# Joined edge pipeline: address tables read eight entries at a time, and the short products of the edge maxima set between a step's two scores

## The chip, the cores and the metric

The kernel runs on one core of one Trainium2 chip. The metric is the device time of one execution in microseconds (us). Three runs of the kernel before gave 5714.72, 5715.69 and 5716.29 us; the median is 5715.69 us.

## What is computed

Two graph layers on one graph of 12500 nodes and 200000 edges, sorted by target node. The first is an attention layer with four heads, the second a mean over neighbours.

```
h = relu(layernorm(x));  x_l = h @ W_l + b_l;  x_r = h @ W_r + b_r
m = leaky_relu(x_l[src] + x_r[dst] + edge_attr @ W_e, 0.2)      # edges and self loops
alpha = sum over features of m * att                             # one per edge and head
ex = exp(alpha - segment_max(alpha, dst)[dst])
out = segment_sum(x_l[src] * ex / (segment_sum(ex, dst)[dst] + 1e-16), dst).mean(heads) + bias
x = x + relu(batchnorm(out));  h = relu(layernorm(x))
x = x + segment_mean(h[src], dst) @ w_l.T + h @ w_r.T + b
```

## The kernel before

Edges are cut into 1664 slots of at most 128 edges (NS), each slot lying in one block of 128 target nodes. The program has three stages.

*Preparation.* VectorE (V) works out the tables of the slots (which block, which bank of PSUM, which first edge); SyncE (S) writes them one after the other to DRAM (`tabD`, `bankD`, `needD`), where they are turned, and reads them back into rows of `sm`: `bT` is the block of each slot, `banks_of[0]` the PSUM address of its sums, `banks_of[1]` the PSUM address where its inputs are turned. SyncE's queue then carries the normalised rows (`hD`), the relative targets (`relD`, `relF`) and the keys (`keyD`). ScalarE (A) reads the keys back at its step `KEYS` of a loop over node blocks; VectorE makes flags of them (L412) and in the same loop stores the `x_r` products of all 98 blocks (L497). `SOURCES` is the step at which ScalarE takes up the table of source nodes.

*Joined edge pipeline*, the place of the change. It goes in steps p of two slots each. Each engine has its own code for "first" (32 steps), a hardware loop over "all" (25 turns of 32 steps) and "last" (27 steps). TensorE (P), in `products()`, does in step p, in this order: the sums of step p-27 (L735), the turning of the two slots of p (L700), short products for the maxima of a group of 16 steps (`maxima(p)`: L741 at p%16 = 2, L744 and L745 at 3, L748 and L749 at 5, L752 at 6, L756 at 10), the score of slot 0 of step p-1 (L717, L718), `addresses(p+1)`, and the score of slot 1. ScalarE, in `copies()`, copies the turned slots (L806, L807) and the finished sums out of PSUM (L809, L811); TensorE's next sums wait for the second of these through the flow `fl`. VectorE, in `scores()`, weighs and adds up the scores (L893, L921), makes one-hots (L902, L609), scaled rows (L913) and the scans of the maxima (L850 to L863). GpSimd gathers source rows (L668); SyncE loads edge rows, and once in 16 steps the flags (L643 to L646), and only behind these tells TensorE, through `hc`, that the next slots are there.

A `Table` keeps 16 registers of an engine. When a slot in a new group of 16 is asked for, it loads the registers of that group by one instruction from the row in `sm` (L593); the address is then worked out by register instructions. All this is done by the engine's sequencer, in program order with the matmuls that it issues. `bT` gives a block number, which `score` multiplies by 264 and adds an offset to, just ahead of each score (L713). At each new part of the code ("first", each turn of the loop, "last") the group is unknown and is loaded again: six, four and two entries. There also stand some 19 waits that set the flows' semaphores back (`close`).

*The rest*: self loops, normalisation and the second layer, whose length GpSimd's 1564 gathers set (L1495). The change does not touch it.

Of the kernel before, what the change touches and what calls it, by code (L numbers as in the profile page):

```python
# [4 lines left out]
NB = 98  # L5
NP = NB * 128
NT = 1563
NS = 1664
G = 128
# [3 lines left out]
MC = H * WC  # L13
# [4 lines left out]
XO = 6634  # L18
LAG = 27
NG2 = NS // 32  # L20
KEYS, FLAGS, SOURCES = 14, 18, 6


def build(nc, x, src_t, dst_t, dfirst, ea, w_l, b_l, w_r, b_r, w_e, rep, bias, v_l, v_r, cst, trow, out):
# [5 lines left out]
    ds = bass.ds  # L30
    V, A, P, Q, S = nc.vector, nc.scalar, nc.tensor, nc.gpsimd, nc.sync

    def sb(name, shape, dt=f32):
        return nc.alloc_sbuf_tensor(name, shape, dt).ap()

    def dram(name, shape, dt=f32):
        return nc.dram_tensor(name, shape, dt, kind="Internal").ap()
# [32 lines left out]
    alq = sb("alq", [128, 2, 64])  # L70
    lmS = sb("lmS", [128, 4, 64])
    sm = sb("sm", [128, 17, NB])
    bT, *banks_of = (sm.rearrange("p k b -> p (k b)")[32 * t:32 * t + 1, 0:NS].bitcast(i32) for t in range(3))
    sc2 = sb("sc2", [128, 5])
    ini, fmin = sc2[:, 0:1], sc2[:, 3:5]
    rc = sb("rc", [128, NB])
# [9 lines left out]
    relF = dram("relF", [128, NS + 32])  # L86
    relD = dram("relD", [NHALF + 1, 16 * 128], bf16)
    tabD = dram("tabD", [2, NS], i32)
    bankD = dram("bankD", [3, NS + 1], i32)
    tab3D = dram("tab3D", [3, NS], i32)  # L90
    NQ1 = NS // 4
    needD = dram("needD", [1, NQ1], i32)
# [5 lines left out]
    class Tick:  # L98


        def __init__(self, name):
            self.s, self.n = nc.alloc_semaphore(name), 0
# [47 lines left out]
    def dma(eng, o, i, t):  # L150
        t.on(eng.dma_start(o, i), 16)

    def v(ins):

        sv.on(ins)
        sv.wait(V)
# [14 lines left out]
    dG, dB, dM, dSr = dsem(), dsem(), dsem(), dsem()  # L171
# [56 lines left out]
                                 ALU.is_le, ALU.mult, accum_out=cnt[:, k:k + 1]))  # L228
    v(V.tensor_tensor(cnt, cnt, below, ALU.add))
    tI, tI3, slot = sb("tI", [128, 3, 13], i32), sb("tI3", [128, 13], i32), sm[:, 6, 0:13]  # L230
    tI4, tI5 = sb("tI4", [128, 2, 13], i32), sb("tI5", [1, 2], i32)
    v(V.tensor_copy(tI[:, 0, :], cnt))
    sv.wait(Q)
    dI = tab(2).bitcast(i32).rearrange("p (k e) -> p k e", e=128)
# [31 lines left out]
    for t in range(2):  # L266
        v(V.tensor_scalar(over3, third, 2.0 - t, -3.0, ALU.is_ge, ALU.mult))
        v(V.tensor_tensor(over3, over3, third, ALU.add))
        v(V.tensor_scalar(over3, over3, 512.0, 2944.0 + 512.0 * t, ALU.mult, ALU.add))
        v(V.tensor_copy(tI4[:, t, :], over3))  # L270
    v(V.memset(over3[0:1, 0:1], 2432.0))
    v(V.memset(over3[0:1, 1:2], 2944.0))
    v(V.tensor_copy(tI5, over3[0:1, 0:2]))
# [6 lines left out]
    with nc.allow_non_contiguous_dma(reason="three small tables, once"):  # L280
        for r in range(2):
            dma(S, tabD[r, :].rearrange("(k p) -> p k", p=128), tI[:, 1 + r, :], dB)
        dma(S, bankD[0, 0:NS].rearrange("(k p) -> p k", p=128), tI3, dB)
        for t in range(2):
            dma(S, bankD[1 + t, 1:NS + 1].rearrange("(k p) -> p k", p=128), tI4[:, t, :], dB)
            dma(S, bankD[1 + t, 0:1].rearrange("(a b) -> a b", a=1), tI5[:, t:t + 1], dB)
        dma(S, needD[0, 0:NQ1].rearrange("(k p) -> p k", p=32), tN[3:128:4, :], dB)

    halves = slice(0, NB // 2), slice(NB // 2, NB)
# [92 lines left out]
    dB.wait(S)  # L382
    dma(S, bT, tabD[0:1, :], dB)
    dma(S, banks_of[0], bankD[0:1, 0:NS], dB)
    with nc.allow_non_contiguous_dma(reason="each second entry of two small tables"):
        for t in range(2):
            dma(S, banks_of[1][:, t:NS:2], bankD[1 + t:2 + t, 0:NS:2], dB)
# [112 lines left out]
    sv.wait(P)  # L500
    dH.wait(Q, S)
    dSt.wait(S)
    dFl.wait(S)
    dM.wait(S)


    def sems(name, n):
# [59 lines left out]
    def active(p, mode, lag):  # L567

        return p >= lag if mode == "first" else p < lag if mode == "last" else True
# [8 lines left out]
    class Table:  # L578
# [1 line left out]

        made = {}

        def __init__(self, eng, tab, i, name, top, span=G, some=16):
            self.eng, self.tab, self.i, self.top, self.span, self.some = eng, tab, i, top, span, some
            if name not in self.made:
                self.made[name] = [eng.alloc_register(f"{name}{j}") for j in range(16)]
            self.regs, self.group = self.made[name], None

        def __call__(self, j):
            if j // self.some != self.group:  # L590
# [5 lines left out]
    def ahead(eng, ap):  # L596

        eng.lower_ap(ap)
        return ap
# [3 lines left out]
    def load_rel_turned(unit, slot):  # L603
        S.dma_start(rB[:, slot, :, :].rearrange("p s e -> p (s e)"),
                    relD8[unit, :].rearrange("a c -> (a c)").partition_broadcast(128)).then_inc(mb[slot].s, 16)
# [3 lines left out]
        return V.tensor_scalar(ohT[:, k % 2, :, :], rB[:, (k // 2) % 2, 4 * (k % 2):4 * (k % 2) + 4, :], pidx, None, ALU.is_equal)  # L609

    relD8 = relD.rearrange("a (b c) -> (a b) c", c=8 * 128)
    load_rel_turned(ds(0, 1), 0)
    for h in range(4):
        S.dma_start(mS[:, h, :], srcD[:, 16 * h:16 * h + 16]).then_inc(ix[h].s, 16)
    v(V.memset(cL[:, 128:132], BIGNEG))
    v(V.memset(cR[:, 124:128], BIGNEG))
    v(V.memset(ex9[:, :, :, 8:9], 1.0))
# [7 lines left out]
    def loads():  # L625

        with S.Fori(0, NS // 64) as i:
            et = Table(S, tabD[1:2, :], i, "e", NT * 128 - 128, 64)
            for k in range(16):
                zs.take(S)  # L630
                for j in range(4 * k, 4 * k + 4):
                    S.dma_start(Z(j)[:, 64:128], ea[ds(et(j), 128), :]).then_inc(es[k % 8].s, 16)
                if k % 2 == 0:
                    u = (k // 2 + 1) % 2
                    mf[u].take(S)
                    load_rel_turned(ds(i * 8 + k // 2 + 1, 1), u)
                if k % 4 == 2:
                    mrf.take(S)
                    S.dma_start(mR[:, k // 4, :], relF[:, ds(i * 64 + 16 * (k // 4), 16)]).then_inc(mr[k // 4].s, 16)
                if k % 8 == 6:  # L640
                    g, o = k // 8, 32 * (k // 8)
                    s2f.take(S)
                    S.dma_start(FLG[:, g, :], flagD[ds(i * 64 + o, 32), :].unsqueeze(1).to_broadcast([32, 4, 129])).then_inc(gl[g].s, 16)  # L643
                    S.dma_start(FS[:, g, :], flagT[:, ds(i * 64 + o, 32)]).then_inc(gl[g].s, 16)
                    for t in range(2):
                        S.dma_start(FM[:, g, t, :], fminD[t:t + 1, ds(i * 64 + o, 32)]).then_inc(gl[g].s, 16)  # L646
                if k % 4 == 0:
                    take1(S, go.s)
                S.wait_ge(g1[k], 64)
                S.sem_inc(hc.s, 1)  # L650
                if k % 4 == 3:
                    S.sem_inc(told.s, 1)
                    S.dma_start(mS[:, k // 4, :], srcD[:, ds(i * 64 + 4 * k + 52, 16)]).then_inc(ix[k // 4].s, 16)
            close(zs, mrf, s2f, *mf)
# [23 lines left out]
    def products():  # L678

        def some(i, mode, steps):  # L680
            block = Table(P, bT, i, "pb", NB - 1, 64)
            bank, turns = Table(P, banks_of[0], i, "sl", 3072, 64), Table(P, banks_of[1], i, "gt", 3456, 64)
            to, at = {}, {}

            def addresses(p):

                if active(p, mode, LAG):
                    at[p] = [ahead(P, SUMP[:, ds(bank(2 * (p - LAG) + t), AC)]) for t in range(2)]
                if active(p, mode, 0):
                    to[p] = [ahead(P, ap) for ap in turned_to(turns, p, mode)]  # L690
                elif p < steps:
                    to[p] = [ahead(P, SUMP[:, ds(turns(2 * (min(p, LAG - 2) - LAG + 1) + t), 1)]) for t in range(2)]
# [17 lines left out]

            def score(p, t):
                j = 2 * p + t
                xr = ahead(P, BIG[:, ds(block(j) * MC + XO, MC)])  # L713
                if j % 4 == 0:
                    oh_rdy.take(P)
                m = PS[:, 2 * (p % 2) + t, 0:MC]
                P.matmul(m, zo1[:, p % 2, 128 * t:128 * t + 128], Wz, start=True, stop=False)  # L717
                ins = P.matmul(m, ohT[:, (j // 4) % 2, j % 4, :], xr, start=False, stop=True)  # L718
                if t == 1:
                    ins.then_inc(m_rdy.s, 1)  # L720

# [38 lines left out]
            for p in range(steps):  # L760
                scored = active(p, mode, 1)
                if scored:
                    zo_rdy.take(P)
                if active(p, mode, LAG):
                    sums(p)
                if active(p, mode, 0):
                    turn(p)
                else:
                    forget(p)
                if scored:  # L770
                    free1.take(P)
                elif mode == "last" and p == 2:
                    free1.take(P, 2)
                if active(p, mode, 16):
                    maxima(p)
                if scored:
                    score(p - 1, 0)
                addresses(p + 1)
                if scored:
                    score(p - 1, 1)  # L780
            close(*(f for f in (hc, *es, free1, zo_rdy, oh_rdy, fl, x_rdy, px_rdy, o2_rdy, rs, s2b, fr) if f.n))
# [3 lines left out]
    def copies():  # L785

        def some(i, mode, steps):
            block, bank = Table(A, bT, i, "ab", NB - 1, 64), Table(A, banks_of[0], i, "ak", 3072, 64)
            turns = Table(A, banks_of[1], i, "an", 3456, 64)
            for p in range(steps):  # L790
                main, s3 = active(p, mode, 0), active(p, mode, LAG)
                if p % 2 == 1 and active(p, mode, 25):
# [838 lines left out]
```

## Time and profile before

| | |
|---|---|
| median of three runs | 5715.69 us |
| the profiled execution | 5709.44 us, its span 5708.1 us |
| preparation | up to 149.7 us |
| joined pipeline | 149.7 to some 3420 us |
| mean granted clock of TensorE | 0.80 of full speed |

Times in the rows below are microseconds from the span's start, and durations in microseconds, unless a column says ns. "Issue" is a wait for which the profile shows no other engine: here TensorE's own sequencer.

### The profile page before, as it was taken

What the parts mean: (1) busy time and instruction counts of PE and PEld (TensorE: products, weight loads), DVE (VectorE), ACT (ScalarE), POOL (GpSimd) and SP (SyncE); (2) the same over time, 40 slices, a digit from 0 to 9 for tenths busy, and PEclk for the clock granted to TensorE, in tenths of its full rate; (3) what the DMA queues carried; (4) which work ended last, traced back from release to release, by engine and by line L of the source; (5) the groups of instructions that cost most, each with busy time, mean ns of one, the idle gap of its engine ahead of it and who ended that gap; (6) DMA issues with size and microseconds to landing.
All of it is one profiled execution on the core that took longest, in us unless ns stands there. A gap on an engine that the chain in (4) does not pass through costs nothing. (4 is left out here: it accounts for less than half of the span.)

```text
span 5708.1 us, 75071 instructions
## 1 busy us (share of the span) xinstructions
PE 3731.7 (65%) x17303; PEld 2757.3 (48%) x17304; DVE 2783.0 (49%) x5085; ACT 1834.3 (32%) x6626; POOL 3187.0 (56%) x3281
## 2 busy tenths in 40 slices
PE   4999999999999999999999978531112212112121
PEld 3777777777777777777777746420000000000000
DVE  7666666666666666666666638731111111111112
ACT  2355454455554555554455444410000000000000
POOL 3655555555555555555555500057777777777777
PEclk9999999999999999999999968765555555555555
DMA  8222222222222222222222201141111111111112
GB/s 108 62 57 52 54 53 53 56 52 54 56 53 53 52 56 54 53 55 54 53 53 57 53 13 39 44 61 40 40 40 40 40 40 40 40 40 40 40 40 60
DMA packets 532967, 284.57 MB, mean 50 GB/s; under 512 B 434923, under 2 KB 453125, under 8 KB 532667
## 3 DMA queue, kind: packets, MB, share of 16 engines
q0 software_dynamic: 104800, 134.17, 12.5%
q1 hardware_dynamic: 402862, 137.72, 10.6%
q10 hardware_dynamic: 25005, 10.02, 1.1%
q14 instruction: 275, 2.25, 0.1%
q8 instruction: 25, 0.41, 0.0%
HBM read 264.71 MB, written 16.05 MB: 49 GB/s over the span
## 5 line engine op out<-in xcount | busy, mean ns | idle before, releaser
L1495 POOL DMA_INDIRECT BR<-g2D,mS x1564 | 1482.2, 948 | 705.6 <-issue 694.4
L1522 PE MATMUL PS<-BR,ZR 128*128 x1664 | 391.0, 339 | 1555.4 <-SPq L1472 1516.5
L668 POOL DMA_INDIRECT ZR<-hD,mS x832 | 828.9, 996 | 889.2 <-PEq L730 625.5
L668 POOL DMA_INDIRECT AL<-hD,mS x832 | 829.4, 997 | 686.1 <-PEq L730 439.8
L735 PE MATMUL PS<-BR,AL 128*128 128x329 f32 x3328 | 1119.1, 459 | 114.2 <-issue 76.8
L893 DVE SCALAR_TENSOR_TENSOR PS<-PS,a 128x528 f32<-128x528 f32 x832 | 595.1, 715 | 1055.4 <-PE PS L718 1055.4
L717 PE MATMUL PS<-Wz,AL 128*128 128x264 f32 x3328 | 1052.7, 398 | 78.4 <-issue 78.3
L1537 DVE TENSOR_TENSOR ZR<-PS,ZR 128x512 bf16<-128x512 f32 x416 | 287.0, 691 | 1613.9 <-PE PS L1522 1613.5
L1522 PEld LDWEIGHTS PS<-BR,ZR 128*128 128x128 bf16 x1664 | 173.0, 104 | 1773.2 <-SPq L1472 1563.9
L718 PE MATMUL PS<-BR,AL 128*128 x3328 | 1016.0, 387 | 0.0
L735 PEld LDWEIGHTS PS<-BR,AL 128*128 128x128 f32 x3328 | 624.4, 195 | 376.8 <-issue 153.6
L806 ACT COPY AL<-PS 128x128 f32 (+1 forms) x832 | 221.5, 266 | 1580.0 <-PE PS L700 1511.2
L718 PEld LDWEIGHTS PS<-BR,AL 128*128 128x128 f32 x3328 | 634.3, 191 | 112.4
L717 PEld LDWEIGHTS PS<-Wz,AL 128*128 128x128 f32 x3328 | 564.3, 192 | 184.7 <-issue 130.9
L1553 ACT ACTIVATE BR<-PS,rc 128x192 f32<-128x192 f32 x96 | 35.1, 417 | 1904.5 <-PE PS L1522 1731.3
L921 DVE TENSOR_REDUCE BR<-PS 128x8 f32<-128x528 f32 x832 | 579.5, 696 | 0.3
L809 ACT COPY BR<-PS x832 | 375.4, 451 | 61.3 <-PE PS L706 61.3
L811 ACT COPY BR<-PS x832 | 361.2, 434 | 26.3
L700 PEld LDWEIGHTS PS<-C,ZR 128*128 128x128 f32 x1664 | 261.1, 199 | 83.7 <-issue 14.9
L902 DVE TENSOR_TENSOR AL<-C,mR 128x512 f32<-128x512 f32 x416 | 282.9, 680 | 16.4 <-PE PS L706 16.4
L700 PEld LDWEIGHTS PS<-C,AL 128*128 128x128 f32 x1664 | 249.3, 190 | 72.7 <-SPq L650 4.7
L700 PE MATMUL PS<-C,ZR 128*128 128x128 f32 x1664 | 263.7, 283 | 4.5 <-issue 2.1
(298 smaller groups left out, 3669.6 us busy)
## 6 DMA issues: line engine op xcount, KB each, us to landing
BR<-relD SPq DMA_DIRECT2D x209, 256.0 KB
ZR<-ea SPq DMA_DIRECT2D x832, 32.0 KB
AL<-ea SPq DMA_DIRECT2D x832, 32.0 KB
BR<-g2D,mS POOLq DMA_INDIRECT x1564, 2.5
ZR<-hD,mS POOLq DMA_INDIRECT x832, 2.4
AL<-hD,mS POOLq DMA_INDIRECT x832, 2.5
AL<-hD SPq DMA_DIRECT2D x28, 224.0 KB, 2.7
BR<-flagD SPq DMA_DIRECT2D x52, 64.5 KB
```

The costliest lines, as they stand in the source:

```text
L668: Q.indirect_dma_start(Z(j)[:, 0:64], None, hD, bass.IndirectOffsetOnAxis(mS[:, j // 16, j % 16:j % 16 + 1], 0)).then_inc(g1[k], 16)
L700: ins = P.matmul(to[p][t], Z(j), ident, start=True, stop=True, skip_group_check=True)
L717: P.matmul(m, zo1[:, p % 2, 128 * t:128 * t + 128], Wz, start=True, stop=False)
L718: ins = P.matmul(m, ohT[:, (j // 4) % 2, j % 4, :], xr, start=False, stop=True)
L735: P.matmul(at[p][t], oh2[:, k % 2, (j + t) % 4, :], R2[:, k % 2, (j + t) % 4, :], start=False, stop=False, skip_group_check=True)
L809: A.copy(to[0], frm[0]).then_inc(aw.s, 1)
L811: A.copy(to[1], frm[1]).then_inc(fl.s, 1)
L893: V.scalar_tensor_tensor(m, m, 0.0, bc(a8.unsqueeze(1), [128, 2, MC]), ALU.max, ALU.mult).then_inc(wt_rdy.s, 1)
L921: V.tensor_reduce(alq2[:, (p // 16) % 2, 8 * (p % 16):8 * (p % 16) + 8].rearrange("p (s h) -> p s h", h=H), m.rearrange("p s (h c) -> p s ...
L1495: Q.indirect_dma_start(ring3[:, j * 192:j * 192 + 192], None, g2D, bass.IndirectOffsetOnAxis(mS[:, (j // 16) % 4, j % 16:j % 16 + 1], 0)). ...
L1522: ins = P.matmul(sums, oh3[:, (j // 4) % ONES, j % 4, :], rows, start=False, stop=False, skip_group_check=True)
L1537: V.tensor_tensor(oh3[:, q % ONES, :, :], bc(iota_ps.unsqueeze(1), [128, 4, 128]), bc(rel3[:, ds(i * 64 + 4 * q, 4)].unsqueeze(2), [128, 4 ...
```

## The change

Four things. The tables of TensorE and ScalarE in the pipeline are loaded eight entries at a time (into the same 16 registers), and at the start of a loop turn and of "last" the group is taken as known, so that the load there falls away. A new table, `banks_of[2]`, holds for each slot the address of its block's `x_r` itself; it takes one more write of 1664 entries to DRAM and one more read. TensorE's addresses of a step are all worked out in `addresses`, and its order in a step becomes: sums, turning, score of slot 0, addresses, maxima, score of slot 1. And at the start of the pipeline SyncE no longer waits for the flags, and loads the source table before it waits for the relative targets; `SOURCES` goes from 6 to 2.

```diff
-KEYS, FLAGS, SOURCES = 14, 18, 6
+KEYS, FLAGS, SOURCES = 14, 18, 2
...
+    v(V.tensor_scalar(over3, bcl, float(MC), float(XO), ALU.mult, ALU.add))
+    v(V.tensor_copy(tI4[:, 2, :], over3))
...
             dma(S, bankD[1 + t, 0:1].rearrange("(a b) -> a b", a=1), tI5[:, t:t + 1], dB)
+        dma(S, bankD[3, 0:NS].rearrange("(k p) -> p k", p=128), tI4[:, 2, :], dB)
         dma(S, needD[0, 0:NQ1].rearrange("(k p) -> p k", p=32), tN[3:128:4, :], dB)
...
     dma(S, banks_of[0], bankD[0:1, 0:NS], dB)
+    dma(S, banks_of[2], bankD[3:4, 0:NS], dB)
...
     dSt.wait(S)
-    dFl.wait(S)
-    dM.wait(S)
...
-        def __init__(self, eng, tab, i, name, top, span=G, some=16):
+        def __init__(self, eng, tab, i, name, top, span=G, some=16, there=None):
...
-            self.regs, self.group = self.made[name], None
+            self.regs, self.group = self.made[name], there
...
-    load_rel_turned(ds(0, 1), 0)
     for h in range(4):
         S.dma_start(mS[:, h, :], srcD[:, 16 * h:16 * h + 16]).then_inc(ix[h].s, 16)
+    dM.wait(S)
+    load_rel_turned(ds(0, 1), 0)
...
                     s2f.take(S)
+                    dFl.wait(S)
...
-            block = Table(P, bT, i, "pb", NB - 1, 64)
-            bank, turns = Table(P, banks_of[0], i, "sl", 3072, 64), Table(P, banks_of[1], i, "gt", 3456, 64)
-            to, at = {}, {}
+            known = mode != "first"
+            node = Table(P, banks_of[2], i, "pb", XO + (NB - 1) * MC, 64, 8, -1 if known else None)
+            bank = Table(P, banks_of[0], i, "sl", 3072, 64, 8, -2 * LAG // 8 if known else None)
+            turns = Table(P, banks_of[1], i, "gt", 3456, 64, 8, (2 - 2 * LAG) // 8 if known else None)
+            to, at, xr = {}, {}, {}
...
+                if active(p, mode, 1):
+                    xr[p] = [ahead(P, BIG[:, ds(node(2 * p - 2 + t), MC)]) for t in range(2)]
...
-                xr = ahead(P, BIG[:, ds(block(j) * MC + XO, MC)])
...
-                ins = P.matmul(m, ohT[:, (j // 4) % 2, j % 4, :], xr, start=False, stop=True)
+                ins = P.matmul(m, ohT[:, (j // 4) % 2, j % 4, :], xr[p + 1][t], start=False, stop=True)
...
+                if scored:
+                    score(p - 1, 0)
+                addresses(p + 1)
                 if active(p, mode, 16):
                     maxima(p)
                 if scored:
-                    score(p - 1, 0)
-                addresses(p + 1)
-                if scored:
                     score(p - 1, 1)
...
-            block, bank = Table(A, bT, i, "ab", NB - 1, 64), Table(A, banks_of[0], i, "ak", 3072, 64)
-            turns = Table(A, banks_of[1], i, "an", 3456, 64)
+            known = mode != "first"
+            block = Table(A, bT, i, "ab", NB - 1, 64, 8, -2 * LAG // 8 if known else None)
+            bank = Table(A, banks_of[0], i, "ak", 3072, 64, 8, -2 * LAG // 8 if known else None)
+            turns = Table(A, banks_of[1], i, "an", 3456, 64, 8, (2 - 2 * LAG) // 8 if known else None)
```

## Rows read from the trace of the kernel before

**Rows 1.** The page, part 1: busy time, share of the span, instructions.
```profile
PE 3731.7 (65%) x17303; PEld 2757.3 (48%) x17304; DVE 2783.0 (49%) x5085; ACT 1834.3 (32%) x6626; POOL 3187.0 (56%) x3281
```

**Rows 2.** Waits of TensorE, 400 to 3000 us: waited for, total, times, longest.
```profile
PE PS L717 <- issue: 65.9, 84, 0.8
PE PS L735 <- issue: 62.4, 27, 2.9
```

**Rows 3.** Timeline of TensorE, a bare step and p%8 = 1: start, duration, work, [idle].
```profile
1413.24 1.27 PE L735 MATMUL PS<-BR,AL 128*128 128x329 f32 x4
...
1415.69 0.61 PE L717 MATMUL PS<-Wz,AL 128*128 128x264 f32 x2
...
1416.58 1.27 PE L735 MATMUL PS<-BR,AL 128*128 128x329 f32 x4
...
1419.98 0.71 PE L717 MATMUL PS<-Wz,AL 128*128 128x264 f32 x2 [0.80 <-issue]
...
1420.97 0.44 PE L735 MATMUL PS<-BR,AL 128*128 128x329 f32 x1
```

**Rows 4.** Timeline of TensorE, L735 at p%32 = 27, first and last of 25.
```profile
344.91 1.37 PE L735 MATMUL PS<-BR,AL 128*128 128x329 f32 x4
...
3300.62 1.37 PE L735 MATMUL PS<-BR,AL 128*128 128x329 f32 x4
```

**Rows 5.** Timeline of TensorE, p%16 = 3 to 6.
```profile
1424.42 1.27 PE L735 MATMUL PS<-BR,AL 128*128 128x329 f32 x4
1425.53 0.61 PE L700 MATMUL PS<-C,AL 128*128 128x128 f32 x4
1426.25 0.38 PE L744 MATMUL PS<-C,BR 128*1 128x128 f32 x2
...
1428.67 1.27 PE L735 MATMUL PS<-BR,AL 128*128 128x329 f32 x4
...
1432.25 1.35 PE L735 MATMUL PS<-BR,AL 128*128 128x329 f32 x4
...
1436.39 1.27 PE L735 MATMUL PS<-BR,AL 128*128 128x329 f32 x4
...
1438.54 0.30 PE L752 MATMUL PS<-C,BR 128*128 128x128 f32 x1 [0.44 <-DVE BR L863]
...
1440.57 0.71 PE L735 MATMUL PS<-BR,AL 128*128 128x329 f32 x2
```

**Rows 6.** Timeline of TensorE, from one turn of the loop to the next.
```profile
1471.81 0.61 PE L718 MATMUL PS<-BR,AL 128*128 x2
1475.25 2.53 PE L735 MATMUL PS<-BR,AL 128*128 128x329 f32 x4 [2.83 <-issue]
...
1480.27 1.27 PE L735 MATMUL PS<-BR,AL 128*128 128x329 f32 x4
```

**Rows 7.** Stretches: from:to, length, busy by engine (instructions), granted clock, DMA, GB/s.
```profile
124.95:130.00 5.05, 3.79 (x20) 3.08 (x19) 3.06 (x8) 1.23 (x5) 0.00 (x0) 1.00 1.07 288
178.10:184.30 6.20, 4.17 (x17) 3.58 (x18) 2.07 (x4) 0.43 (x2) 4.67 (x6) 0.77 0.43 103
1475.10:1478.50 3.40, 3.25 (x9) 2.44 (x10) 0.00 (x0) 0.00 (x0) 0.00 (x0) 0.50 0.26 59
```

**Rows 8.** Timelines of VectorE and TensorE, p = 9 of "first" (one long load).
```profile
169.47 0.71 DVE L921 TENSOR_REDUCE BR<-PS 128x8 f32<-128x528 f32 x1
171.52 0.71 PE L717 MATMUL PS<-Wz,AL 128*128 128x264 f32 x2 [0.17 <-issue]
```

**Rows 9.** Timeline of ScalarE at p%16 = 3.
```profile
1424.29 1.06 ACT L795 ACTIVATE BR<-AL,BR 128x64 f32<-128x64 f32 x4
1426.48 0.27 ACT L806 COPY AL<-PS 128x128 f32 x1 [1.13 <-PE PS L700]
```

**Rows 10.** Timelines of SyncE's queue and of ScalarE in the preparation.
```profile
27.59 22.53 SPq L151 DMA_DIRECT2D bankD<-tI  x5
...
97.92 0.43 ACT L481 COPY BR<-PS 128x128 f32<-128x128 f32 x2 [5.54 <-DMA relF<-BR]
```

More of the change, by code:

```diff
@@ L72, in build @@
     sm = sb("sm", [128, 17, NB])
-    bT, *banks_of = (sm.rearrange("p k b -> p (k b)")[32 * t:32 * t + 1, 0:NS].bitcast(i32) for t in range(3))
+    bT, *banks_of = (sm.rearrange("p k b -> p (k b)")[32 * t:32 * t + 1, 0:NS].bitcast(i32) for t in range(4))
     sc2 = sb("sc2", [128, 5])
@@ L88, in build @@
     tabD = dram("tabD", [2, NS], i32)
-    bankD = dram("bankD", [3, NS + 1], i32)
+    bankD = dram("bankD", [4, NS + 1], i32)
     tab3D = dram("tab3D", [3, NS], i32)
@@ L230, in build @@
     tI, tI3, slot = sb("tI", [128, 3, 13], i32), sb("tI3", [128, 13], i32), sm[:, 6, 0:13]
-    tI4, tI5 = sb("tI4", [128, 2, 13], i32), sb("tI5", [1, 2], i32)
+    tI4, tI5 = sb("tI4", [128, 3, 13], i32), sb("tI5", [1, 2], i32)
     v(V.tensor_copy(tI[:, 0, :], cnt))
@@ L773, in some @@
                     free1.take(P, 2)
-                if active(p, mode, 16):
-                    maxima(p)
                 if scored:
@@ L778, in some @@
                 addresses(p + 1)
+                if active(p, mode, 16):
+                    maxima(p)
                 if scored:
```

## The prediction

> **What bounds the kernel now.** I read the page's first part, then TensorE's waits over the long middle stretch, then its timeline step by step. The page has no engine busy above 65% of the span [rows 1], but it mixes two stages: the second layer is paced by gathers and is not touched, the joined pipeline is paced by TensorE. There a step in which nothing stands in the way takes 3.34 us from one L735 to the next (1413.24 to 1416.58), matmul behind matmul [rows 3]. Thirty-two of these are 106.8 us. A turn of the loop takes 123.1 us: (3300.62 - 344.91) / 24 [rows 4]. The 16.3 us between are not matmul flow, and the timeline shows where they lie:
>
> - p%8 = 1, four times a turn: 1420.97 - 1416.58 = 4.39 us, of which TensorE is idle 0.80 us ahead of slot 1's L717, for its own sequencer [rows 3]; 84 such waits in 21 turns [rows 2]. Each costs 1.05 us, 4.2 a turn. Two loads of 16 entries stand in that step: the blocks' ahead of slot 0's score, the turning addresses' behind it.
> - p%16 = 3, 4, 5, 6: 4.25, 3.58, 4.14 and 4.18 us, differences of L735 starts [rows 5]. That is 2.79 over four bare steps, 5.6 a turn.
> - The change of turn: from the last L718 to the second L735 8.46 us, where 0.45 + 3.34 would do: 4.7 us too much. TensorE is idle 2.83 us, and then its sums take 2.53 us and not 1.27 [rows 6], as the granted clock is 0.50, which is 1.2 GHz and not 2.4 [rows 7].
> - The rest, 1.8 a turn, lies at p%16 = 2, 10 and 11. I leave it as it is.
>
> **The loads.** From the start of a step's sums to slot 1's first matmul a bare step takes 1415.69 - 1413.24 = 2.45 us, all of it matmuls, so the sequencer needs no more than that; at p%8 = 1 it took 1419.98 - 1416.58 = 3.40 [rows 3]. Two long loads with a little register work cost at least 0.95, so one at least 0.45. From above: in step 9 of "first" the score's buffer came free at 170.18, with VectorE's L921, and the score started at 171.52 [rows 8]; in these 1.3 us stood one long load and two pieces of register work. I take 0.9 for the load, nearer to that row as it has the least beside it, and 3.40 - 1.8 = 1.6 for the rest of the sequencer's work. A short load is not in the trace: 0.45 if it goes by entries, 0.9 if the price is fixed. After the change no step of TensorE has more than one, nodes at p%4 = 0, turning at 1, banks at 2: 1.6 + 0.45 to 0.9 = 2.05 to 2.5 us, covered by the 2.45 of matmuls; the multiplication by 264 is gone too. I take no stall. It saves 1.05 at 4 x 25 places in the loop and once in "first": 101 x 1.05 = 106 us. There are now 24 loaded steps in 32. If the price is fixed and the long load were cheaper than I take it (L), a loaded step would show 3.40 - 2L + L - 2.45 = 0.95 - L, at most 0.5 us.
>
> ScalarE has two loads in one step, at p%8 = 3, behind L795: 2.19 us from there to L806 [rows 9], while the turned slots were there at 1425.53 + 0.61 = 1426.14 [rows 5], so it is up to 0.3 late. Short loads come in pairs at each p%4 = 3: at half price in time, at full price up to 0.3 late also in steps 7 and 15, whose next sums wait for ScalarE through `fl`.
>
> The Trainium skill, "TensorE: Matmul & The Clock Gate" (the section on the array's architecture), gives TensorE's queue 64 places. A step here issues 32 instructions, a weight load for each of 16 matmuls, so by that rule two steps of work could lie ahead, every load would be covered, and this term would be nought. The rows do not agree: 0.80 us idle in each eighth step, as a step's sums wait for ScalarE's copy of the step before and the lead starts anew there.
>
> **The short products.** They stand behind the turning, and a wait for VectorE there stops what is behind. At p%16 = 3 the turning leaves TensorE free 0.45 behind its start, at 1425.98, and L744 starts at 1426.25; at 6, free at 1436.39 + 1.11 + 0.45 = 1437.95, L752 starts at 1438.54, waiting for L863 [rows 5]. After the change slot 0's score, 0.89 us of matmuls, goes first and covers both waits, and its longer last pass hides more of the first short weight load. Gains: 0.35 at 3, 0.65 at 6, 0.10 at 5; the products' own time stays. At 2, 4 and 10 I take nothing. Sum 1.10 per group of 16 steps, 52 groups: 57 us. Nothing that VectorE waits for comes later: each short product still precedes the slot 1 score whose end starts VectorE's step. Lower end nought: VectorE's own chain may be what is late next.
>
> **The change of turn.** In its idle time lie some 19 waits, register work, and two loads (six and four entries). The loads go, 0.9 to 1.8 us. I take 1.4, which leaves 1.4 us idle. Does the clock still fall? It fell after 2.83 us of idling, and after some 2.0 (6.20 - 4.17, clock 0.77 over the stretch), not after 1.3 (5.05 - 3.79, clock 1.00) [rows 6, 7]. After 1.4 I take it to hold, which gives 1.26 for the sums and some 0.3 for the turning. Less 0.1 for the third address pair: 2.9 a change, 26 changes, 75 us. Ends: 1 and 4 us each.
>
> **What it costs.** The new table is one more large write on SyncE's queue: the five there, three of them large, took 22.53, at most 7.5 for each large one, and later ScalarE stands 5.54 us for `relF`, which comes through the same queue [rows 10]. Nothing absorbs that; the source table's earlier start hides nothing that is waited for, as the pipeline starts when VectorE has stored the last block. I take 6 us, bounds 0 and 8. SyncE's new wait in the loop is satisfied; 19 waits fit into 2.83 us [rows 6], so it is 0 to 0.15; I take 0.06, 52 times: 3 us.
>
> **Sum.** 106 + 57 + 75 - 6 - 3 = 229 us. The profiled execution took 5709.4 us: 5709.4 - 229 = 5480. The median lies 6.3 us above it: 5487 us.
>
> **The rivals.**
> A. The short load costs as much as the long one and is a little exposed, on TensorE and in ScalarE's pairs. For it: TensorE's lead at a step's start is small. Against: the step behind the stalled one (1424.42 - 1420.97 = 3.45) holds a long load and shows no idle time [rows 3, 5], though its lead is longer. At 0.15 us per loaded step, 24 x 26 x 0.15 = 94 back: 5581.
> B. The 1.4 us idle still brings the half clock: 1.65 x 26 = 43 back, 5530. For it: 2.0 did, and nothing between is in the trace. [...]
> C. Moving the short products does nothing, VectorE being late in their place, so that part of the change doesn't do what it says: 57 back, 5544.
> D. Slower: the short load has a fixed price and the sequencer's other work is long, so that each of the 24 loads a turn ends behind slot 0's score. It decides from 229 / (24 x 26) = 0.37 us exposed, that is L at 0.58 or less; at its bound of 0.5, 5487 + 312 = 5799. Against: the 1.3 us of rows 8 leave 0.7 for two pieces of register work then.
>
> **How the numbers follow.** Forecast 0.57 (own range 5440 to 5525, from 2 to 4 us a change of turn and 0 to 8 in the preparation), A 0.15, B 0.14, C 0.08, D 0.04, no difference 0.02. The range 5435 to 5580 leaves out D, no difference, half of A and some of the forecast's edges. A measurement of this kernel tells 0.2% (11 us) from no change: faster 0.94, within it 0.02, slower 0.04.
>
> **What would show it.** No issue wait at L717; p%8 = 1 at 3.34 us; L752 without a wait; p%16 = 3 at 3.9 and 6 at 3.5; some 1.4 us idle at the change of turn and then L735 at 1.27; the first L700 6 us later. A shows as short issue waits at p%4 = 0, 1, 2; B as L735 at 2.53; C as new waits of TensorE for VectorE. The forecast is wrong if a turn does not fall from 123.1 to near 114.

## The result, and the profile after

The changed kernel takes 5490.39 us, the median of four runs (5487.16 to 5493.62), against 5715.2 us (5710.64 to 5716.29) for the kernel before, measured beside it: a ratio of 0.9608, 95% interval 0.9591 to 0.9625. The forecast was 5487. The profiled execution has a span of 5487.4 us against 5708.1.

First the engines' busy time, of the page of the changed kernel:

```profile
PE 3661.0 (67%) x17303; PEld 2693.4 (49%) x17304; DVE 2788.4 (51%) x5087; ACT 1834.6 (33%) x6626; POOL 3179.3 (58%) x3281
```

TensorE has the same 17303 matmuls and is 70.7 us less busy than in [rows 1], though no matmul is gone. Most of that is the half clock at the change of turn, which is gone (below): by [rows 7], 3.40 us at half clock, it costs some 1.7 us in each of 26 changes, an estimate. The other 150 us of the 220.7 by which the span is shorter are idle time that went. TensorE's waits from 400 to 3000 us (waited for, total, times, longest):

```profile
PE PS L742 <- ACT BR L820: 16.3, 19, 1.1
PE PS L742 <- issue: 14.4, 27, 0.6
```

The row of the second score, 65.9 us in 84 waits in [rows 2], has no successor; its line is L724 now. The sums (L742, before L735) still wait for the sequencer once a turn, 0.6 us at most and not 2.9. They wait for ScalarE's copy 16.3 us in all, 19 times, where the kernel before had 3.8 us in 3 waits.

TensorE's timeline of the changed kernel (start, duration, work, idle time before it): the first and the last row are the sums at p%32 = 27 of the code for "first" and of the last turn, 25 turns apart; between them stand a step p%8 = 1 (1450.85 to 1454.18), the steps p%16 = 3 to 6 (from 1457.63), and a change of turn (from 1503.54).

```profile
228.96 1.38 PE L742 MATMUL PS<-BR,AL 128*128 128x329 f32 x4
...
1450.85 1.27 PE L742 MATMUL PS<-BR,AL 128*128 128x329 f32 x4
...
1453.30 0.61 PE L724 MATMUL PS<-Wz,AL 128*128 128x264 f32 x2
...
1454.18 1.27 PE L742 MATMUL PS<-BR,AL 128*128 128x329 f32 x4
...
1457.63 1.27 PE L742 MATMUL PS<-BR,AL 128*128 128x329 f32 x4
...
1460.17 0.38 PE L751 MATMUL PS<-C,BR 128*1 128x128 f32 x2
...
1461.69 1.27 PE L742 MATMUL PS<-BR,AL 128*128 128x329 f32 x4
...
1465.27 1.35 PE L742 MATMUL PS<-BR,AL 128*128 128x329 f32 x4
...
1469.41 1.27 PE L742 MATMUL PS<-BR,AL 128*128 128x329 f32 x4
...
1471.86 0.27 PE L759 MATMUL PS<-C,BR 128*128 128x128 f32 x1
...
1472.86 1.27 PE L742 MATMUL PS<-BR,AL 128*128 128x329 f32 x4
...
1503.54 0.61 PE L725 MATMUL PS<-BR,AL 128*128 x2
1504.66 1.35 PE L742 MATMUL PS<-BR,AL 128*128 128x329 f32 x4 [0.51 <-issue]
...
1509.05 1.35 PE L742 MATMUL PS<-BR,AL 128*128 128x329 f32 x4 [0.81 <-ACT BR L820]
...
3089.64 1.37 PE L742 MATMUL PS<-BR,AL 128*128 128x329 f32 x4
```

A turn takes (3089.64 - 228.96) / 25 = 114.4 us, 8.7 less than by [rows 4] (the table below has it from a shorter stretch, 114.5). The p%8 = 1 step takes 1454.18 - 1450.85 = 3.33 us, 4.39 in [rows 3]. The steps p%16 = 3 to 6 take 4.06, 3.58, 4.14 and 3.45 us, where [rows 5] gave 4.25, 3.58, 4.14 and 4.18; L759 (before L752) has no wait. At the change of turn 0.51 us is left of the 2.83 idle of [rows 6], and the sums behind it take 1.35 us and not 2.53. The stretch there shows a granted clock of 1.00, the full 2.4 GHz, where [rows 7] had 0.50 (from:to, length, busy by engine with instructions, granted clock, DMA share, GB/s):

```profile
1504.50:1508.00 3.50, 3.34 (x16) 2.64 (x16) 1.88 (x3) 0.44 (x3) 0.94 (x1) 1.00 0.62 136
```

Averaged over each profile from 330 to 3120 us, a step taken from the start of its sums to that of the next:

| us per turn | before | after | less |
|---|---|---|---|
| four steps p%8 = 1, over 3.34 each | 4.2 | 0.1 | 4.2 |
| p%16 = 3 and 6, twice | 16.9 | 15.0 | 1.8 |
| change of turn, steps 31 and 0 | 11.7 | 8.4 | 3.3 |
| p%32 = 12 and 28 | 6.7 | 7.4 | -0.7 |
| whole turn | 123.1 | 114.5 | 8.6 |

The row with the minus is new. TensorE's weight loads in step 28 of the changed kernel show it:

```profile
1491.46 0.52 PEld L708 LDWEIGHTS PS<-C,AL 128*128 128x128 f32 x4 [0.57 <-SPq L654]
1492.99 0.30 PEld L724 LDWEIGHTS PS<-Wz,AL 128*128 128x128 f32 x2 [0.34 <-issue]
```

The turning waits for SyncE's word (`hc`, L654), and slot 1's score behind it then waits for TensorE's own sequencer.

Starts and ends. From the first turning to the last sums the pipeline takes 3266.4 us before and 3037.1 after, 229.3 less. The first turning comes 11.2 us later (160.85 against 149.69), and what follows the pipeline is 2.5 us shorter. As the experiments below show, the 3037.1 repeats to 0.6 us and the 11.2 doesn't repeat.

### The profile page after: what moved, and what is told of

The parts are those of the page before. It is cut to its first block and busy times, and to the rows that moved or that the text cites. A ratio compares the mean times of both kernels' runs of the same rounds, so it can differ in the third digit from the quotient of the medians.

```text
span 5487.4 us, 75475 instructions
## 1 busy us (share of the span) xinstructions
PE 3661.0 (67%) x17303; PEld 2693.4 (49%) x17304; DVE 2788.4 (51%) x5087; ACT 1834.6 (33%) x6626; POOL 3179.3 (58%) x3281
## 5 line engine op out<-in xcount | busy, mean ns | idle before, releaser
L742 PE MATMUL PS<-BR,AL 128*128 128x329 f32 x3328 | 1094.1, 451 | 63.2 <-ACT BR L820 41.8
L724 PE MATMUL PS<-Wz,AL 128*128 128x264 f32 x3328 | 1035.2, 392 | 0.0
L742 PEld LDWEIGHTS PS<-BR,AL 128*128 128x128 f32 x3328 | 614.1, 192 | 323.6 <-issue 100.0
L725 PEld LDWEIGHTS PS<-BR,AL 128*128 128x128 f32 x3328 | 631.3, 190 | 109.5
L724 PEld LDWEIGHTS PS<-Wz,AL 128*128 128x128 f32 x3328 | 542.9, 190 | 74.8 <-issue 28.7
L708 PEld LDWEIGHTS PS<-C,ZR 128*128 128x128 f32 x1664 | 247.6, 190 | 79.5 <-SPq L654 5.8
L708 PE MATMUL PS<-C,AL 128*128 128x128 f32 x1664 | 254.8, 275 | 1.4
```

The lines of the kernel that those rows point to most:

```text
L708: ins = P.matmul(to[p][t], Z(j), ident, start=True, stop=True, skip_group_check=True)
L725: ins = P.matmul(m, ohT[:, (j // 4) % 2, j % 4, :], xr[p + 1][t], start=False, stop=True)
L742: P.matmul(at[p][t], oh2[:, k % 2, (j + t) % 4, :], R2[:, k % 2, (j + t) % 4, :], start=False, stop=False, skip_group_check=True)
```

## The experiments

Each kernel was timed in rounds with the kernel before on the same chip. There are three sets, four kernels each, in which the kernel before took 5713.0, 5713.7 and 5703.1 us; so ratios are compared across sets, and times within one (or between the first two sets and the changed kernel, whose kernel before lay within 2.2 us of theirs). "Pipe" is the profiled time from the first turning to the last sums, "turn" the time from the first sums to those 25 turns later, by 25.

| kernel | median us | ratio to before, 95% interval | pipe us | turn us |
|---|---|---|---|---|
| before | 5715.2 | 1 | 3266.4 | 123.1 |
| changed | 5490.4 | 0.9608 (0.9591 to 0.9625) | 3037.1 | 114.4 |
| e1_order_back | 5572.0 | 0.9749 (0.9733 to 0.9765) | 3113.0 | 117.2 |
| e2_sixteen | 5494.8 | 0.9619 (0.9603 to 0.9635) | 3031.0 | 113.9 |
| e3_reload | 5627.9 | 0.9846 (0.983 to 0.9863) | 3170.3 | 119.5 |
| e4_before_eight | 5652.1 | 0.9891 (0.9874 to 0.9907) | 3198.2 | 120.5 |
| e5_before_order | 5658.6 | 0.9904 (0.9888 to 0.9921) | 3221.9 | 121.4 |
| e6_four | 5506.5 | 0.9638 (0.9622 to 0.9654) | 3062.6 | 115.3 |
| e7_wait_ahead | 5471.3 | 0.9577 (0.9561 to 0.9593) | 3020.2 | 113.6 |
| e10_flags_behind | 5463.9 | 0.9562 (0.9546 to 0.9578) | 3014.6 | 113.4 |
| e12_scalar_reload | 5609.3 | 0.9835 (0.982 to 0.985) | 3168.7 | 119.6 |
| e8_node_late | 5479.2 | 0.9604 (0.9591 to 0.9617) | 3037.7 | 114.3 |
| e9_sources6 | 5480.1 | 0.9605 (0.9592 to 0.9618) | 3037.4 | 114.3 |
| e11_best | 5454.5 | 0.956 (0.9547 to 0.9573) | 3013.2 | 113.4 |

### The order of the short products

e1, in the changed kernel:

```diff
+                if active(p, mode, 16):
+                    maxima(p)
                 if scored:
                     score(p - 1, 0)
                 addresses(p + 1)
-                if active(p, mode, 16):
-                    maxima(p)
```

> The changed kernel with the short products of the maxima put back ahead of slot 0's score; all else as changed. Theory (the waits for VectorE's scans were covered by slot 0's score): p%16 = 3 goes from 4.06 to 4.25 us, p%16 = 6 from 3.45 to 4.18, 5 stays at 4.14, so 0.92 us per group of 16 steps, 52 groups, 48 us: 5538 us. Rival C (the order does nothing, VectorE would be late in turn): 5490 us, the steps unchanged.

It took 82 us more than the changed kernel, where 48 was expected. TensorE's waits name the two halves:

```profile
PE PS L759 <- DVE BR L872: 19.4, 44, 0.4
...
PE PS L724 <- issue: 14.4, 44, 0.4
```

The first is the wait for VectorE at p%16 = 6, back as in [rows 5]. The second is new to both kernels: in that step (p%4 = 2) an eight-entry load of the bank table stands behind the late short product, and the step takes 4.67 us where before had 4.18: 0.49 in each of 52 groups, 25 us. e5 makes the same edit alone in the kernel before, the other way round.

> The kernel before with only the order changed: score of slot 0, addresses, then the maxima (tables of 16, loads at the change of turn as before). Theory: the new order alone takes away what the trace of after lacks at p%16 = 3 and 6, 4.25 - 4.06 = 0.19 and 4.18 - 3.45 = 0.73 us, 0.92 in each of 52 groups: 48 us off 5713, 5665 us, steps p%8 = 1 still at 4.39 and the turn at 121.3. Rival C (the short products are late for VectorE's sake and the gain of the changed kernel in these steps came with its loads): 5713. Rival: the order is worth in this kernel what putting it back costs in the changed one (82 us): 5631.

Its pipe is 44.5 us shorter, its median 55 us (interval 45 to 64), and p%16 = 3 and 6 take 4.06 and 3.45 us as in the changed kernel. So the order is worth 0.92 us per group, 48 us, by itself, and rival C fell; of the rest of e1's 82, 25 us are a cost that the short tables would have had without the new order, and the last 9 are not placed.

### The length of a load

e2 sets the tables of the changed kernel to 16 entries again (in a step there is still one load at most), e4 sets those of the kernel before to 8 (two still fall in one step), e6 those of the changed kernel to 4.

```diff
-            bank = Table(P, banks_of[0], i, "sl", 3072, 64, 8, -2 * LAG // 8 if known else None)
+            bank = Table(P, banks_of[0], i, "sl", 3072, 64, 16, -2 * LAG // 16 if known else None)
```

So for all six tables of e2; the other two kernels have the same edit with 8 and 4.

> The changed kernel with TensorE's and ScalarE's tables loaded 16 entries at a time again, groups still known at the start of a turn, nodes, order and all else as changed. Theory 1 (a load has a fixed price near 1 us whatever its length; what cost 1.05 us was two in one step): no step longer than with eight, the time within 5 us of 5490, rather below it as half the loads are gone. Theory 2 (the price goes by entries): one long load per step, 0.9 us against 0.45, still just under the cover, but steps 12 and 28, which have no lead, would be 0.4 longer each: 5490 + 20 = 5510. Theory 3 (length is what counted): p%8 = 1, 2 and 0 show 0.5 to 1 us again, 5560 to 5600.

> The kernel before with nothing changed but the tables of the pipeline loaded eight entries at a time (two short loads now stand in one step at each p%4 = 1, and a turn begins with loads as before). Theory 1 (fixed price near 1 us): the stall of 1.05 us stands at eight steps of a turn and not at four, 4.2 us a turn, 105 us more: 5820 us. Theory 2 (by entries): two short loads cost what one long did, no stall at L717, 105 us less: 5610 us.

> The changed kernel with tables of four entries, so that the bank table and the turning table are both loaded in each even step, twice as many loads in all; ScalarE's turning table is loaded again at a change of turn. Theory 1, the price of a load goes by its entries and two short ones are covered: within 15 us of the changed kernel, 5490 to 5505 (some 15 for ScalarE's load at the change of turn). Theory 2, each load has a fixed price of 0.9 us whatever its length: two in one step stall it by 1.05 us as at p%8 = 1 before, 16 steps in 32: 26 x 16 x 1.05 = 437, 5927 us.

e2 is the changed kernel within 5 us: with one load in a step its length is hidden. That was the result of the first theory, of a fixed price, but it doesn't speak for it. The second theory had steps 12 and 28 longer by the long load, and with groups of 16 no load falls in those two. e4 gained 61 us where a fixed price would have lost 105 and a price by entries alone should have gained 105. The p%8 = 1 steps fell to about 3.37 us with two short loads in them, and p%16 = 6 rose from 4.18 to 4.83, for the reason seen in e1, which takes 34 us of the gain back. Its waits are:

```profile
PE PS L752 <- DVE BR L863: 19.0, 43, 0.4
PE PS L717 <- issue: 16.3, 43, 0.4
```

e6 came out at 5506.5, at the upper edge of its first theory and 420 us from the second. (Two tables are loaded in each even step, as its expectation says, but they are the node and the bank table; the turning one falls in odd steps.) The even steps in general stay at 3.34 us. So a load has a price that goes mostly by its entries, and rival D is gone.

The steps 12 and 28, in which the turning has waited for SyncE and the sequencer has no lead, give a size. Without a load in it (e2) step 12 takes 3.34 us; with one eight-entry load 3.52, with two four-entry loads 3.75. If the rest of the price goes by entries, two loads of four against one of eight differ by one fixed part alone: 0.2 us (0.23 in step 12, 0.26 in step 28). And two loads of 16 against two of 8 gained 4.39 - 3.37 = 1.0 us in e4, so eight entries cost at least 0.5. These are estimates: at least 0.7 us for a short load, 1.2 for a long one, and so at most 3.40 - 2.4 = 1.0 for the sequencer's other work up to slot 1's first score. I had taken 0.9 for the long one and 1.6 for the rest.

### The change of turn

e3 takes the group as unknown at each turn, on TensorE and on ScalarE; e12 on ScalarE alone.

```diff
-            known = mode != "first"
+            known = False
```

> The changed kernel with no group taken as known, so that each turn begins with loads again (TensorE 2, 6 and 4 entries, ScalarE 6, 6 and 4); all else as changed. Theory 1 (fixed price near 1 us a load): idle at the change of turn from 0.5 back to 2.8 to 3.6 us, the granted clock falls to 0.5 in each turn again, 3.3 to 4.3 us a turn over 26 changes: 5575 to 5600 us. Theory 2 (price by entries, 0.06 us each): idle 1.2 us, clock stays at full, 5490 + 20 = 5510 us. Rival (the half clock hung on something else than the idle time): idle up, but L742 stays at 1.27 us: 5555.

> The changed kernel with ScalarE's three tables loaded again at each change of turn, TensorE's taken as known. It splits what the reload on both engines costs (e3_reload, 138 us over the changed kernel, 5.1 a turn). Theory: TensorE's own three loads cost it, as the idle time there has no releaser on another engine; ScalarE, already some 1 us late with p%32 = 0, adds at most 1 us a turn: 5490 to 5516. Rival: ScalarE's late copies hold TensorE's sums: 5600 or more, with waits of L742 for ScalarE.

Both theories missed in size: e3 came out 28 us above its highest figure, and in e12 the rival held. e3 costs 138 us over the changed kernel, 5.1 a turn by the steps 31 and 0, which is more than the whole change had won there, as it has three loads on TensorE ahead of the first sums (before had two). In its timeline the sums wait for their own sequencer and then run at half clock (granted 0.50):

```profile
373.35 2.53 PE L742 MATMUL PS<-BR,AL 128*128 128x329 f32 x4 [4.04 <-issue]
```

That is 1.2 us for the third load (4.04 against 2.83 in [rows 6]) and 1.16 for each of the two that the change took away ((2.83 - 0.51) / 2). I had put them at 0.7. But e12 costs the same as e3, with TensorE's loads gone: its pipe is 3168.7, the other's 3170.3. The timelines of e12, first ScalarE's and then TensorE's, show why (TensorE's first row is the last score of the step before):

```profile
352.35 0.43 ACT L820 COPY BR<-PS  x1
360.34 0.27 ACT L815 COPY AL<-PS 128x128 f32 x1 [7.56 <-issue]
...
361.15 0.43 ACT L820 COPY BR<-PS  x1
```

```profile
356.81 0.61 PE L725 MATMUL PS<-BR,AL 128*128 x2
361.83 2.12 PE L742 MATMUL PS<-BR,AL 128*128 128x329 f32 x4 [4.41 <-ACT BR L820]
```

ScalarE stands 7.56 us between two turns, all of it in its own sequencer; in the changed kernel the same place reads

```profile
1507.56 0.27 ACT L815 COPY AL<-PS 128x128 f32 x1 [3.92 <-issue]
```

Three loads are 3.6 us, again 1.2 each. The second sums of a turn wait for that copy, and behind 4.41 us of idling they run mostly at half clock (2.12 us and not 1.35; in 17 of 24 turns 2.5). Step 0 is 3.5 us longer than in the changed kernel, and step 1, with the slow clock, 1.75. The two engines change turns beside each other: ScalarE's reloads alone cost the 5 us, and TensorE's on top of them nothing. So the gain needed ScalarE's to be taken away. What TensorE's alone would cost was not run; 3.5 us of idling and the half clock behind it, as e3 shows them, would come to much the same. I had worked this term out on TensorE alone, though the trace of the kernel before shows that ScalarE's own sequencer was what ended last in some turns (waits from 400 to 3000 us, about 7.6 us each):

```profile
ACT AL L806 <- issue: 53.4, 7, 7.8
```

What is left of this term is ScalarE's 3.9 us of waits and register work, which makes the 0.81 us wait of the second sums.

Why a load costs 1.2 us there, with six, four or two entries, where in mid turn eight cost some 0.7, stays open: at a change of turn the registers are used at once, and the runs don't separate that from anything else that is peculiar to the place. e6 has a load near it. With groups of four TensorE loads its turning table in step 31, the last of a turn, for step 0 of the next (with groups of eight it does so in step 29), and the idle time ahead of the first sums is 1.1 to 1.3 us in all 25 turns, 0.7 more than in the changed kernel:

```profile
1508.95 1.35 PE L742 MATMUL PS<-BR,AL 128*128 128x329 f32 x4 [1.26 <-issue]
```

This load stands ahead of the change and not in it, and it costs 0.7 and not 1.2. The clock stays at full behind that idle time (1.35 us, granted 1.00 from 400 to 3000 us).

### The stall at steps 12 and 28

e7 waits once, ahead of the loop; e10 leaves the wait and moves the flag loads.

```diff
+    dFl.wait(S)
...
                     s2f.take(S)
-                    dFl.wait(S)
```

> The changed kernel with SyncE's wait for the flag writes (dFl) once ahead of its loop of loads and not in it. Theory: the stall of 0.50 us at p%32 = 28 and 0.18 at 12 is not the new wait, but that SyncE tells TensorE of the next slots only behind six issues of loads: 5490, steps 28 and 12 as in the changed kernel. Rival, the new wait costs what the stall is (0.3 us each time): 52 x 0.33 = 17 off, 5473, and p%32 = 28 at 3.34.

```diff
+                if k % 4 == 0:
+                    take1(S, go.s)
+                S.wait_ge(g1[k], 64)
+                S.sem_inc(hc.s, 1)
                 if k % 8 == 6:
                     g, o = k // 8, 32 * (k // 8)
...
                     for t in range(2):
                         S.dma_start(FM[:, g, t, :], fminD[t:t + 1, ds(i * 64 + o, 32)]).then_inc(gl[g].s, 16)
-                if k % 4 == 0:
-                    take1(S, go.s)
-                S.wait_ge(g1[k], 64)
-                S.sem_inc(hc.s, 1)
```

> The changed kernel, with SyncE's loads of the flags issued behind its word to TensorE (hc) and not ahead of it. Theory: the wait of the turning at p%32 = 28 and p%16 = 12 for SyncE goes, 0.68 us a turn, 25 turns: 17 off, 5473 us, both steps at 3.34. Rival: the flags then land later and VectorE's short work of the maxima waits for them, at p%16 = 3 to 6: 5490 or more, with waits of VectorE for the flag loads.

In e7 my theory fell. The time is the rival's: the median is 19 us below the changed kernel's, the pipe 16.9 us shorter. Its picture of the steps holds in part: step 28 went from 3.85 to 3.50, not to 3.34, and step 12 from 3.53 to 3.48. So a wait on a semaphore that has long been reached costs 0.4 us a turn in these two steps, 10 us in all; the rest stands in step 0, at 3.91 us and not 4.33. SyncE's queue shows how (start, duration, issues): the flag loads at step 28, first of the changed kernel, then of e7.

```profile
1259.62 0.33 SPq L642 DMA_DIRECT2D mR<-relF  x1
1260.20 0.64 SPq L647 DMA_DIRECT2D BR<-flagD  x1
1260.98 0.48 SPq L648 DMA_DIRECT2D BR<-flagT  x1
1261.58 0.97 SPq L650 DMA_DIRECT2D BR<-fminD  x2
1262.85 1.97 SPq L635 DMA_DIRECT2D AL<-ea  x4
```

```profile
1245.61 0.33 SPq L643 DMA_DIRECT2D mR<-relF  x1
1246.13 0.64 SPq L647 DMA_DIRECT2D BR<-flagD  x1
1246.88 0.52 SPq L648 DMA_DIRECT2D BR<-flagT  x1
1247.53 0.67 SPq L650 DMA_DIRECT2D BR<-fminD  x2
1248.80 2.22 SPq L636 DMA_DIRECT2D AL<-ea  x4
```

The wait itself is 1260.20 - 1259.62 less 1246.13 - 1245.61, 0.06 us, as predicted. But once in each turn there is a pause of 0.3 us on this queue. In e7, and in the kernel before, it lies behind the last flag load and the word to TensorE (1247.53 + 0.67 = 1248.20, next load 1248.80); one instruction more ahead of it and it falls between the two L650 loads (0.97 and not 0.67), ahead of the word. What the pause is, no run tells.

e10 took the flag loads off this path altogether. Steps 12 and 28 are at 3.34 us; the pipe is 22.5 us shorter and the median 26.5, where 17 was expected, and VectorE doesn't wait for the flags. Of the 0.69 us a turn, e7 gives 0.40 to the wait and the pause and leaves 0.28, which goes with the table load in these steps, as e2 has none of it in step 12. The rest of e10's gain is in step 0, 3.97 against 4.33, as in e7. In e1, e2, e8 and e9, which leave SyncE's flag loads as in the changed kernel, step 0 takes 4.2 to 4.3 us, so the gain there seems to come with the flag loads; but the step ranges from 3.3 to 5 us within a run, and how it comes is not explained.

### The preparation

e8 moves the write of `bankD[3]` behind the store of the relative targets, e9 sets `SOURCES` back to 6, e11 joins the edits of e8 and e10.

```diff
-        dma(S, bankD[3, 0:NS].rearrange("(k p) -> p k", p=128), tI4[:, 2, :], dB)
...
+    with nc.allow_non_contiguous_dma(reason="a small table, once"):
+        dma(S, bankD[3, 0:NS].rearrange("(k p) -> p k", p=128), tI4[:, 2, :], dB)
```

```diff
-KEYS, FLAGS, SOURCES = 14, 18, 2
+KEYS, FLAGS, SOURCES = 14, 18, 6
```

> The changed kernel with the new table's write to DRAM (bankD row 3) moved from among the other tables to behind the store of the relative targets, on the same queue. Theory: the new write holds up everything behind it on SyncE's queue in the preparation by some 6 us, and the landing of the relative targets by 11: the first turning comes 5 to 11 us earlier, 5480 to 5485. Rival: what is late is VectorE's own work or the gathers of the source table, and the start stays: 5490.

> The changed kernel with ScalarE taking up the table of source nodes at step 6 of its loop again, not at step 2. Theory: its wait of 5.6 us at step 2 for the rows that are turned there falls in time that ScalarE has to spare or not at all: start within 2 us, 5488 to 5492. Rival: this wait is part of the 11 us by which the pipeline starts later: 5484 to 5486.

> The changed kernel with both: flag loads behind SyncE's word to TensorE (26 us alone) and the new table's write behind the store of the relative targets. Theory: the two add up, 5464 less what e8_node_late shows, 5453 to 5459. Rival: the flags or the later table come too late somewhere: 5464 or more.

Neither of the first two moved anything: ratios of 0.9604 and 0.9605 against 0.9608. e11 is e10's ratio, 0.956, so the move adds nothing there either. e10 and e11 are the fastest kernels here, about 27 us below the changed one (e10 by its median, e11 by its ratio: (0.9608 - 0.956) x 5715).

What the three sets do tell is how a single profile misled here. The first turning came at:

| preparation as | first set | second set | third set |
|---|---|---|---|
| before | 158.59 (e4) | 147.79 (e5) | |
| changed | 163.81, 162.96, 161.86 (e1, e2, e3) | 153.54, 150.98, 155.18 (e6, e7, e10) | 151.64 (e12) |
| changed, with the edit of e8 or e9 | | | 153.49, 151.20, 154.89 (e8, e9, e11) |

The same preparation starts the pipeline anywhere from 151 to 164 us, mostly by set. Within a set the changed one is 4.3 and 5.4 us later, so its cost is near 5 us, an estimate from one profile of the kernel before in each set, and most of the 11.2 between the two first profiles is scatter. What moves is the landing of the relative targets, for which ScalarE stood 9.27 us and not 5.54 [rows 10]; in the eleven profiles where ScalarE waits for them, the first turning follows that copy by 49 to 55 us, wherever it stands between 98 and 113:

```profile
108.77 0.43 ACT L485 COPY BR<-PS 128x128 f32<-128x128 f32 x2 [9.27 <-DMA relF<-BR]
```

## Why the prediction was right, and where its steps were not

- **The loads, 106 us.** Measured 4.2 us a turn at the four steps, 4.2 expected. The two prices under it were off (above): a long load is dearer (1.2 and not 0.9) and the work beside it less (1.0 at most and not 1.6). Both errors leave a single load under the 2.45 us of matmuls, so the term held. e4 and e2 show two ways to the same end: half the entries, or one load in a step.
- **The short products, 57 us.** Measured 48: 0.20 at p%16 = 3 where I had 0.35, 0.73 at 6 where I had 0.65, nothing at 5 where I had 0.10. The step that was mis-sized is the cover at 3: of 0.27 us idle ahead of the first short product 0.09 is left (1460.17 - 1459.63 = 0.54, a bare score takes 0.45), and the weight load behind it is not hidden any better.
- **The change of turn, 75 us.** Measured 3.3 us a change, 87 over 26, where I had 2.9. Idle time fell to 0.51 and not to 1.4, as a load there costs 1.2 us and not 0.7. The clock held. (The half clock of the kernel before lies in every turn, but not always on the first sums: behind 2.83 to 2.88 us of idling they take 1.35 to 2.53 us, so the row that I worked from is the upper end.) And the term left ScalarE out; had its tables not been taken as known too, e12 shows that 5 us a change would be missing.
- **SyncE's new wait, -3 us.** Missed. The wait is 0.06 us, but what it pushes ahead of the word to TensorE is 0.3 once a turn, and the loaded steps 12 and 28 had no lead: -17 us together. The rule that I applied to p%8 = 1 (the sums wait, so the lead starts anew) I didn't apply to the turning's wait for `hc`.
- **The preparation, -6 us.** About 5 by comparison within a set. The one pair of profiles alone (11.2) would have called it a miss beyond its bound of 8.
- In the pipeline the sum was 106 + 57 + 75 - 3 = 235. The measured terms are 106 + 48 + 87 - 17 = 224, and the profile gives 229.3; the other 5 us lie in "first" and "last", which the terms by turns don't reach. That the median came within 4 us of 5487 is luck: misses of 9, 12 and 14 us cancel.

Rival A: no load is exposed in a bare step, only behind a wait. Rival B had no trial in the changed kernel, since 1.4 us of idling never came, but e6 comes near it: behind 1.26 us of idling the clock is 1.00. Two levels are seen at this place: after 0.51 and 1.26 us of idling 1.00, after 2.83 and, in e3, after 4.04 us 0.50. "TensorE: Matmul & The Clock Gate" of the Trainium skill, in the section "Loop structure matters more than you think", has a long wait for a DMA ahead of each tile's matmuls make them run at the low clock. The kernel before and e3 agree, with a wait for the sequencer in the DMA's place; idling of 0.51 or 1.26 us is no such long wait, and the clock held. D fell with e4 and e6, C with e5.

## What to carry to other kernels

An address load by the sequencer is free where the engine has matmuls queued and dear right behind a wait or at the head of a loop turn; so spread loads one to a step, keep them out of the steps whose operands another engine releases late, and carry loaded registers over the loop's edge. Do this on every engine that goes through the same edge: here the reloads of TensorE and ScalarE lay beside each other, and ScalarE's alone cost the whole 5 us. And where a queue tells another engine that data is ready, everything that needn't be ahead of that word goes behind it, satisfied waits too.

## What the runs showed of the hardware

- A register load of two to six entries costs some 1.2 us on TensorE and on ScalarE at the head of a loop turn (e3, e12), and one of four entries in the last step ahead of it 0.7 on TensorE (e6). In mid turn it has a fixed part of 0.2 us and at least 0.5 for eight entries (estimates from e2, e4 and e6).
- At the change of turn TensorE's clock stays at full behind 0.5 us (changed kernel) and 1.26 us (e6) of idling, and falls to half behind 2.83 (before), 4.04 (e3) and 4.41 us (e12).
- A satisfied wait on SyncE costs 0.06 us, but a pause of 0.3 us on its queue that comes once in a turn can change places with it.
- The same preparation ended within a range of 13 us over eight profiles (the changed kernel's and those of e1, e2, e3, e6, e7, e10 and e12), while the unchanged 3037 us of pipeline behind it repeated to 0.6 us in three (3037.1, 3037.7 in e8, 3037.4 in e9).
